# Looking up sixteen small embedding fields by one-hot matmuls instead of seven, with a rearranged start

## The chip, the core and the metric

One core of a Trainium2 chip runs the whole program. The metric is device time in microseconds of one execution. TensorE (PE) multiplies matrices, VectorE (DVE) and ScalarE (ACT) work elementwise, GpSimd (POOL) issues the gathers, SyncE (SP) issues the other transfers.

## The reference

There are 2048 rows. Each row has 40 categorical ids; id number f picks one row of 32 numbers from table f. For each of the 780 pairs of fields (i < j) the reference forms one number, x_i · B_ij · x_j, with a 32x32 matrix B_ij of its own. The 780 numbers and 16 dense ones go through three layers: 796 to 512 (relu), 512 to 256 (relu), 256 to 1.

```python
e = stack([tbl_f[ids[:, f]] for f in range(40)])            # 2048 x 40 x 32
z = einsum('bpd,pde,bpe->bp', e[:, i], B, e[:, j])          # 780 pairs
h = relu(concat([z, dense_ctx]) @ W_top1 + b_top1)
h = relu(h @ W_top2 + b_top2)
y = h @ W_top3
```

Sixteen of the tables have 1000 or 1250 rows; the others have 12,500 or 125,000.

## The kernel before

**Blocks, chunks, cycles.** The rows go through in five blocks of 256, 512, 512, 512 and 256 rows (`ROWS`). Within a block the 40 fields stand in ten chunks of four fields: `x_T` holds a chunk as 4 x 32 partitions by rows of the block, and there are 13 such slots. A unit is a pair of chunks (a, J) with J >= a; there are 55 units, a from 9 down to 0. A cycle is one unit in a block of 512 rows, and up to two units in a block of 256 rows, so the blocks begin at cycles 0, 32, 87, 142 and 197 of 229. Chunk number c of a block (chunk 9 - c of the fields) is first used at unit 0, 1, 3, 6, 10, 15, 21, 28, 36, 45.

**A cycle.** `project(g)` (L547) multiplies the chunk's four fields by their B matrices on PE into `U` (three slots, each of two banks; a cycle takes two slots). `multiply(g, h)` (L472) on DVE multiplies each half by `x_T` into `prod`. `sum_up(g)` (L570) on PE adds the 32 products of a pair by a matmul with `select` into `bank_z`. On PE the order in iteration g of the main loop (L625) is: `project(g+1)`, `sum_up(g-1)`, the small jobs of `MISC_AT[g]`, the turns of `TURN_AT[g]`. On DVE it is: both halves of `multiply(g)`, then the one-hots for the jobs of iteration g+1. Each engine works strictly in this order.

**How fields get into x_T.** Two ways.
- Gather: POOL issues one indirect DMA for each field and each 128 rows (`L348`), in the order of `TURNS`, into one of `R_SLOTS` = 12 slots of `rows`; PE turns the chunk (`turn`, L536) by matmuls with the identity into a `U` slot, ACT copies it to `x_T` (`keep_turn`). A turn stands three cycles ahead of the chunk's first use (two in block 0). 33 fields are gathered: 528 DMAs, 66 in a block of 256 rows and 132 in a block of 512.
- Look-up: seven small tables (`LOOKED`) stay in SBUF as three bf16 pieces that add up to the f32 value (`tabs`; `split_tabs`: ACT rounds, DVE subtracts, ACT rounds, DVE subtracts). A look `(o, q)` is made of ten parts. For each part DVE makes a one-hot of the ids (`one_hot`, L462, four buffers, `ONES`), and PE multiplies it with the pieces (`look`, L508: 3 pieces x the fields of the group, each field in its own 32 columns of the array) into the bank `misc`; ACT copies the result to `x_T` (`keep_look`). Group 0 is all of chunk 9 (36 to 39), group 1 is 0, 2 and 3 of chunk 0.

The ids that the one-hots compare with go through PE (transposed), ACT (f16), a store to DRAM (`idx_rows`) and a broadcast load to 125 partitions (`load_wide`, on SP).

**The layers** of block o-1 run within block o as small jobs on PE (`mlp`, L594): four results of seven parts, two of four parts, one of two parts. `misc` is one bank, so a job begins when ACT has copied the one before it out. `shares(o)` (L126) writes by hand how many cycles each job gets. In a block of 512 rows (o >= 1) it is, in order:

```python
7 cycles x 4 (mlp 0-3), 8 (look (o, 1)), 4, 4, 1 (mlp 4-6), 8 (look (o + 1, 0))   # 53 of 55 cycles
```

In block 0, look (0, 0) runs before the loop, look (0, 1) at cycles 16 to 19 and look (1, 0) at cycles 25 to 28, with 3, 2, 3 and 2 parts to a cycle.

**SP's order at the start:** ids; tables of group 0; W of chunks 0 and 1; the id store; W 2; both id broadcasts; W 3; tables of group 1; dense; W 4 to 9; the layers' weights; then the later broadcasts.

Of the kernel before, what the change touches and what calls it, by code (L numbers as in the profile page):

```python
# [12 lines left out]
P = 128  # L13
# [88 lines left out]

KC, KP = 10, 125
LOOKED = [36, 37, 38, 39, 0, 2, 3]
GROUPS = [(9, [36, 37, 38, 39]), (0, [0, 2, 3])]
VOCAB = {36: 1250, 37: 1250, 38: 1000, 39: 1000, 0: 1000, 2: 1250, 3: 1250}
GATHERED = [[f for f in range(CF) if CF * a + f not in LOOKED] for a in CHUNK_OF_STEP]
GROUP_OF_STEP = {CHUNK_OF_STEP.index(a): q for q, (a, _) in enumerate(GROUPS)}
# [7 lines left out]
JOBS = [("look", 0, 0)]  # L116
# [43 lines left out]
U_USERS = []  # L160
# [6 lines left out]
X_SLOTS, R_SLOTS, P_SLOTS, Z_SLOTS, ONES = 13, 12, 6, 10, 4  # L167
# [6 lines left out]
def turned_with(slot, n):  # L174

    return sum((ROWS[o] // P) * len(GATHERED[c]) for o, c in TURNS[:n + 1] if TURN[(o, c)] % R_SLOTS == slot)


def dlrm_tower(nc, dense_ctx, ids, tables, W_top1, b_top1, W_top2, b_top2, W_top3, bil, out):
    with ExitStack() as ctx:  # L180
# [6 lines left out]
        def sem(name):  # L187
# [6 lines left out]
        idx_wide = [sb(f"idx_wide{q}", [KP, len(fs), NB], F16) for q, (_, fs) in enumerate(GROUPS)]  # L194
# [20 lines left out]
        y = sb("y", [1, NB])  # L215
        dense = sb("dense", [P, SUBS, CF, DIM])
# [43 lines left out]
        def _(sp):  # L260
# [74 lines left out]
        def _(pool):  # L335
# [19 lines left out]
        def _(act):  # L355
            def split_tabs(q):
                cols = group_cols(q)
                act.wait_ge(tabs_landed[q], 16 * len(GROUPS[q][1]))
                nc.scalar.activation(tabs[:, cols, 0, :], stage[:, cols, :], ACT.Copy).then_inc(hi_split, 1)  # L359
                act.wait_ge(rest_made, q + 1)  # L360
                nc.scalar.activation(tabs[:, cols, 1, :], rest[:, cols, :], ACT.Copy).then_inc(mid_split, 1)
# [10 lines left out]
            def keep_turn(o, c):  # L372
                n, N = TURN[(o, c)], ROWS[o]
                at = 2 * (U_USE[("turn", o, c)] % U_SLOTS)
                if o * CHUNKS + c >= X_SLOTS:
                    act.wait_ge(multiplied, last_use(o * CHUNKS + c - X_SLOTS))
                act.wait_ge(turned, n + 1)
                lo, hi = DIM * GATHERED[c][0], DIM * GATHERED[c][-1] + DIM
                nc.scalar.activation(x_T[lo:hi, x_slot(o, CHUNK_OF_STEP[c]), 0:N], U[lo:hi, at, 0:N], ACT.Copy  # L379
                                     ).then_inc(turn_kept, 1)  # L380

            def keep_look(o, q):
                N, (J, fs) = ROWS[o], GROUPS[q]
                n = o * CHUNKS + CHUNK_OF_STEP.index(J)
                if n >= X_SLOTS:
                    act.wait_ge(multiplied, last_use(n - X_SLOTS))
                act.wait_ge(ones_used, LOOK_PART[(o, q, KC - 1)] + 1)
                if q == 1:
                    nc.scalar.activation(x_T[0:DIM, x_slot(o, J), 0:N], misc[0:DIM, 0:N], ACT.Copy)
                    last = nc.scalar.activation(x_T[2 * DIM:, x_slot(o, J), 0:N], misc[2 * DIM:, 0:N], ACT.Copy)  # L390
                else:
                    last = nc.scalar.activation(x_T[:, x_slot(o, J), 0:N], misc[:, 0:N], ACT.Copy)
                last.then_inc(misc_kept, 1)

            def keep_mlp(o, j, bank):
# [7 lines left out]
                else:  # L403
                    if o:
# [29 lines left out]
        def _(dve):  # L434
            nc.vector.memset(stage[:], 0.0).then_inc(stage_zeroed, 1)
# [234 lines left out]
```

## Time and profile before

| | us |
|---|---|
| median of 3 runs (lowest, highest) | 786.67 (785.63, 787.37) |
| the profiled execution | 788.48 |
| its span on the core | 786.7 |
| PE busy | 706.0 (90%) |
| DVE busy | 564.7 (72%) |
| POOL busy | 511.8 (65%) |
| ACT busy | 76.2 (10%) |

The span is the time from the first to the last instruction that the profiler recorded on the core; the execution's own time has some 2 us around it. An engine's busy share is a mean over stages with different limits. In the rows below, an instruction's idle time in brackets is what its engine sat idle before it, with what ended the wait.

### The profile page before, as it was taken

How to read it: one execution, taken by the hardware profiler on the slowest of the kernel's cores; microseconds unless marked ns; L12 is line 12 of the kernel's file. 1: busy time of each engine (PE TensorE's matmuls, PEld its weight loads, DVE VectorE, ACT ScalarE, POOL GpSimd, SP SyncE). 2: the span in 40 equal slices, each digit the busy share in tenths (PEclk: the TensorE clock that was granted, in tenths of full speed). 3: DMA queues.
4: the chain of work that ended last, by engine and by line, in shares of the span. 5: the costliest groups of instructions: out<-in, count | busy, mean ns of one | idle time of the engine just before them, and what ended most of it. 6: DMA issues, size and time to landing. Idle time of an engine off the chain costs nothing.

```text
span 786.7 us, 18185 instructions
## 1 busy us (share of the span) xinstructions
PE 706.0 (90%) x7942; PEld 274.5 (35%) x7942; DVE 564.7 (72%) x584; ACT 76.2 (10%) x136; POOL 511.8 (65%) x535
## 2 busy tenths in 40 slices
PE   2587678958899999999999999999999999998988
PEld 1344444422232332332223233322233234444445
DVE  3657777636689889667789888677788797557660
ACT  2100010100000110110000100000001000110111
POOL 6777777777777777777777777777777777200000
PEclk8669999978999999999999999999999999999999
DMA  4974212100101101200111101100001001000000
GB/s 85 134 97 105 42 29 41 16 14 14 15 14 15 33 15 20 36 15 13 15 15 22 25 14 27 17 15 15 14 14 24 14 15 16 8 2 2 2 2 2
DMA packets 61369, 20.30 MB, mean 26 GB/s; under 512 B 46348, under 2 KB 60485, under 8 KB 61291
## 3 DMA queue, kind: packets, MB, share of 16 engines
q0 software_dynamic: 16896, 8.68, 8.5%
q1 hardware_dynamic: 44395, 10.46, 7.3%
q8 instruction: 63, 1.03, 0.6%
q14 instruction: 15, 0.12, 0.1%
HBM read 19.07 MB, written 0.04 MB: 24 GB/s over the span
## 4 chain that ended last, share of the span: by engine, by line
PE 60%; POOL 20%; issue 10%; DVE 9%; DMA 1%; ACT 0%; DVEq 0%
PE U L564 22%; POOL rows L348 20%; PE bank_z L581 17%; PE misc L611 14%; DVE prod L485 8%; PE misc L519 3%; PE U L542 3%; PE U L611 2%; DVE ones L469 1%; DMA idx<-in_ids 0%; PE bank_z L589 0%; DMA rows<-in_tbl,idx 0%; DVEq L478 0%; ACT h L402 0%; ACT y L406 0%
## 5 line engine op out<-in xcount | busy, mean ns | idle before, releaser
L485 DVE TENSOR_TENSOR prod<-U,x_T 128x1024 f32<-128x1024 f32 (+1 forms) x458 | 500.1, 1134 | 172.7 <-PE U L564 172.4
L348 POOL DMA_INDIRECT rows<-in_tbl,idx x528 | 510.9, 968 | 163.8 <-issue 160.3
L564 PE MATMUL U<-x_T,W 32*128 32x512 f32 (+1 forms) x2116 | 261.1, 556 | 48.6 <-DVE prod L485 43.7
L581 PE MATMUL bank_z<-prod,select 128*32 128x512 f32 (+1 forms) x2100 | 240.6, 527 | 0.0
L564 PEld LDWEIGHTS U<-x_T,W 32*128 32x128 f32 x2116 | 97.4, 188 | 170.2 <-DVE prod L485 107.0
L611 PE MATMUL misc<-z,W 128*32 128x512 f32 (+1 forms) x952 | 125.5, 533 | 0.0
L581 PEld LDWEIGHTS bank_z<-prod,select 128*32 128x32 f32 x2100 | 48.5, 109 | 158.4 <-DVE prod L485 85.0
L519 PE MATMUL misc<-ones,tabs 125*32 125x512 bf16 (+1 forms) x1050 | 71.7, 349 | 10.8 <-DVE ones L469 10.8
L469 DVE TENSOR_SCALAR ones<-idx_wide,row_of 125x2048 bf16<-125x2048 f16 (+3 forms) x100 | 60.1, 623 | 16.4 <-PE misc L519 13.6
L542 PE MATMUL U<-ident,rows 128*32 128x128 f32 x1056 | 47.4, 287 | 14.1 <-DMA rows<-in_tbl,idx 14.1
L611 PEld LDWEIGHTS misc<-z,W 128*32 128x32 f32 x952 | 35.7, 111 | 59.7 <-issue 56.0
L519 PEld LDWEIGHTS misc<-ones,tabs 125*32 125x32 bf16 x1050 | 36.8, 101 | 53.3 <-issue 36.7
L542 PEld LDWEIGHTS U<-ident,rows 128*32 128x32 f32 x1056 | 36.5, 115 | 33.4 <-issue 27.5
L379 ACT ACTIVATE x_T<-U 128x512 f32<-128x512 f32 (+3 forms) x45 | 22.9, 510 | 237.7 <-PE U L542 232.9
L369 ACT ACTIVATE z<-bank_z 128x512 f32<-128x512 f32 (+1 forms) x35 | 17.9, 512 | 252.1 <-PE bank_z L581 228.6
L611 PE MATMUL misc<-h,W 128*32 128x512 f32 (+3 forms) x272 | 37.8, 539 | 0.0
L399 ACT ACTIVATE h<-misc,b 128x512 f32<-128x512 f32 (+1 forms) x17 | 10.6, 624 | 82.8 <-PE misc L611 82.8
L611 PEld LDWEIGHTS misc<-h,W 128*32 128x32 f32 (+1 forms) x272 | 10.1, 108 | 21.6 <-issue 20.5
L611 PE MATMUL U<-z,W 128*32 128x256 f32 x168 | 11.5, 379 | 0.0
L402 ACT ACTIVATE h<-misc,b 128x512 f32<-128x512 f32 (+1 forms) x8 | 5.1, 634 | 45.1 <-PE misc L611 45.1
L619 PE MATMUL U<-ident,idx_f 128*7 128x128 f32 x32 | 4.9, 328 | 5.0 <-DVE idx_f L442 5.0
L456 DVE TENSOR_TENSOR prod<-prod,tabs 128x1280 f32<-128x1280 f32 (+1 forms) x2 | 2.7, 1326 | 8.1 <-ACT tabs L359 8.1
(35 smaller groups left out, 60.1 us busy)
## 6 DMA issues: line engine op xcount, KB each, us to landing
rows<-in_tbl,idx POOLq DMA_INDIRECT x528, 2.4
idx_wide<-idx_rows SPq DMA_DIRECT2D x3, 500.0 KB
idx_wide<-idx_rows SPq DMA_DIRECT2D x3, 375.0 KB
prod<-in_tbl SPq DMA_DIRECT2D x4, 156.2 KB
W<-in_W_top SPq DMA_DIRECT2D x1, 512.0 KB
idx_wide<-idx_rows SPq DMA_DIRECT2D x2, 250.0 KB
prod<-in_tbl SPq DMA_DIRECT2D x3, 125.0 KB
idx_wide<-idx_rows SPq DMA_DIRECT2D x2, 187.5 KB
```

The source lines that it names most:

```text
L348: nc.gpsimd.indirect_dma_start(out=rows[:, n % R_SLOTS, t, f, :], out_offset=None, in_=tables[field][:, :], in_offset=bass.IndirectOffsetO ...
L369: nc.scalar.activation(z[:, at % Z_SLOTS, 0:ROWS[o]], bank_z[:, 0:ROWS[o]], ACT.Copy).then_inc(z_kept, 1)
L379: nc.scalar.activation(x_T[lo:hi, x_slot(o, CHUNK_OF_STEP[c]), 0:N], U[lo:hi, at, 0:N], ACT.Copy).then_inc(turn_kept, 1)
L399: done = nc.scalar.activation(h1[:, j, 0:N], bank[:, 0:N], ACT.Relu, bias=b1[:, j:j + 1])
L402: done = nc.scalar.activation(h2[:, m, 0:N], bank[:, 0:N], ACT.Relu, bias=b2[:, m:m + 1])
L469: nc.vector.tensor_scalar(ones[:, n % ONES, 0:len(fs), 0:N], idx_wide[q][:, :, 0:N], row_of[0:KP, k:k + 1], None, ALU.is_equal).then_inc(o ...
L485: last = nc.vector.tensor_tensor(prod[:, (2 * g + h) % P_SLOTS, 0:R, m * N:(m + n) * N].rearrange("p r (m n) -> p r m n", m=n), U[:, at:at ...
L519: last = nc.tensor.matmul(misc[f * DIM:(f + 1) * DIM, 0:N], tabs[0:KP, LOOKED.index(field), part, k * DIM:(k + 1) * DIM], ones[:, n % ONES ...
L542: last = nc.tensor.matmul(U[f * DIM:(f + 1) * DIM, at, t * P:(t + 1) * P], rows[:, n % R_SLOTS, t, f, :], ident[:], start=True, stop=True, ...
L564: last = nc.tensor.matmul(U[:, at + r % 2, m * N:(m + 1) * N], W[r * DIM:(r + 1) * DIM, at_W:at_W + P], x_T[r * DIM:(r + 1) * DIM, x_slot( ...
L581: last = nc.tensor.matmul(bank_z[r * DIM:(r + 1) * DIM, 0:N], sel, prod[:, (2 * g + r // 2) % P_SLOTS, r % 2, m * N:(m + 1) * N], start=(k ...
L611: last = nc.tensor.matmul(res, lhs, rhs, start=(t == 0), stop=(t == depth - 1), skip_group_check=True)
```

## The change

Sixteen fields are looked up, in four groups of four: `[36-39]`, `[0, 9, 2, 3]`, `[28, 30, 34, 27]`, `[16, 24, 22, 23]`. Groups 2 and 3 are looked up in blocks 0 and 1 only; group 0 is not looked up in block 0, where chunk 9 is gathered. So the gathers fall from 528 to 472: block 0 has 56, block 1 has 96, the blocks of 512 after it have 128 each, the last has 64. The looks by block are 3, 4, 2, 2, 2, and all have four fields.

- The jobs are placed anew. Block 0: looks (0, 2) and (0, 3) before the loop, (0, 1) at cycles 5 to 9 with two parts each, (1, 0) at cycles 18 to 21 and (1, 2) at 22 to 25 with 3, 2, 3, 2 parts. Block 1: look (1, 3) at cycles 32 to 35 with 3, 2, 3, 2 parts, then layers of 5 cycles each and look (1, 1) in six cycles. Blocks 2 and 3: layers of 6 cycles for seven parts and 3 for four, look (o, 1) in six cycles, look (o + 1, 0) in eight, and ten cycles without a job at the end. Block 4: 18 cycles with jobs (25 before).
- Tables of groups 2 and 3 are split before the loop. The splits of groups 1 and 0 are single instructions of ACT and DVE within cycles 1 to 10.
- `idx_wide` is two buffers in turn for all groups; the broadcasts of the third and later looks wait on SP until two looks before them are made.
- `R_SLOTS` is 6 (12 before). The transposed ids of block 0 go first, in a store of their own.
- A chunk of which fields are missing is copied by one ACT instruction for each run of fields; looks of groups 1, 2 and 3 end in 3, 4 and 3 copies.
- DVE clears W1 before the splits instead of after the first one-hots; SP loads dense after the W of all chunks.

```diff
+GROUPS = [[36, 37, 38, 39], [0, 9, 2, 3], [28, 30, 34, 27], [16, 24, 22, 23]]
+LOOKS = [[2, 3, 1]] + [[0, 2, 3, 1] if o <= 1 else [0, 1] for o in range(1, BLOCKS)]
+GATHERED = [[[f for f in range(CF) if CF * a + f not in LOOKED_IN[o]] for a in CHUNK_OF_STEP] for o in range(BLOCKS)]
...
-    found = [(("mlp", o - 1, j), ZT, 7) for j in range(H1 // P)] if o else [(None, 0, 28)]
-    found.append((("look", o, 1), KC, 8))
-    found += [(("mlp", o - 1, j), MLP_DEPTH[j], w) for j, w in ((4, 4), (5, 4), (6, 1))] if o else [(None, 0, 9)]
-    return found + ([(("look", o + 1, 0), KC, 8)] if o + 1 < BLOCKS else [])
+    if o:
+        wide = 3 in LOOKS[o]
+        found = [(("mlp", o - 1, j), ZT, 5 if wide else 6) for j in range(H1 // P)]
+        found[2:2] = [(("look", o, 1), KC, 6)]
+        found = [(("look", o, 3), KC, 4)][:wide] + found
+        found += [(("mlp", o - 1, j), MLP_DEPTH[j], w) for j, w in ((4, 3), (5, 3), (6, 1))]
+    else:
+        found = [(None, 0, 10), (("look", o, 1), KC, 9), (None, 0, 15)]
+    return found + ([(("look", o + 1, q), KC, 8) for q in (0, 2) if q in LOOKS[o + 1]] if o + 1 < BLOCKS else [])
...
-X_SLOTS, R_SLOTS, P_SLOTS, Z_SLOTS, ONES = 13, 12, 6, 10, 4
+X_SLOTS, R_SLOTS, P_SLOTS, Z_SLOTS, ONES = 13, 6, 6, 10, 4
...
             sp.wait_ge(stage_zeroed, 1)
-            load_tabs(0)
+            load_tabs(2)
+            load_tabs(3)
             sp.wait_ge(W_zeroed, 1)
             load_W(0)
+            sp.wait_ge(idx_T_made, 1)
+            sp.dma_start(idx_rows[:, 0:ROWS[0]], idx_T[:, 0:ROWS[0]]).then_inc(first_stored, 16)
             load_W(1)
...
+            load_W(4)
+            load_wide(2)
+            load_wide(3)
+            sp.wait_ge(stage_zeroed, 2)
             load_tabs(1)
+            load_W(5)
+            load_tabs(0)
+            for c in range(6, CHUNKS):
+                load_W(c)
...
+            split_at = {1: (split_hi, 1), 4: (split_mid, 1), 6: (split_hi, 0), 9: (split_mid, 0)}    # ACT, by g
...
+            split_at = {2: (split_rest, 1), 5: (split_low, 1), 7: (split_rest, 0), 10: (split_low, 0)}   # DVE
             for g in range(G):
                 multiply(g, 0)
                 multiply(g, 1)
+                if g in split_at:
+                    split, q = split_at[g]
+                    split(q)
...
+            for o, c in TURN_AT[-2]:
+                turn(o, c)
+            for q in LOOKS[0][:2]:
+                for k in range(KC):
+                    look(0, q, k)
```

## Rows read from the trace of the kernel before

**Rows 1.** Stretches: start:end, length, busy PE PEld DVE ACT POOL, clock, DMA share, GB/s.
```profile
0.00:20.00 20.00, 4.92 (x32) 3.31 (x32) 7.42 (x23) 5.58 (x4) 12.92 (x19) 0.86 0.45 86
20.00:40.00 20.00, 10.56 (x182) 8.06 (x186) 13.24 (x17) 3.04 (x5) 15.73 (x15) 0.67 1.05 133
160.00:180.00 20.00, 12.04 (x108) 4.40 (x108) 7.61 (x7) 1.67 (x3) 15.12 (x17) 0.70 0.09 14
```
**Rows 2.** Timeline of DVE, block 1: start us, us, instruction, in brackets the idle time.
```profile
156.12 1.82 DVE L485 TENSOR_TENSOR prod<-U,x_T 128x1024 f32<-128x1024 f32 x2 [1.38 <-PE U L564]
158.72 2.36 DVE L485 TENSOR_TENSOR prod<-U,x_T 128x1024 f32<-128x1024 f32 x2 [0.78 <-PE U L564]
...
177.21 1.82 DVE L485 TENSOR_TENSOR prod<-U,x_T 128x1024 f32<-128x1024 f32 x2 [10.92 <-PE U L564]
181.94 2.36 DVE L485 TENSOR_TENSOR prod<-U,x_T 128x1024 f32<-128x1024 f32 x2 [2.91 <-PE U L564]
...
195.34 1.82 DVE L485 TENSOR_TENSOR prod<-U,x_T 128x1024 f32<-128x1024 f32 x2 [3.23 <-PE U L564]
...
217.31 1.82 DVE L485 TENSOR_TENSOR prod<-U,x_T 128x1024 f32<-128x1024 f32 x2 [6.59 <-PE U L564]
220.83 2.35 DVE L485 TENSOR_TENSOR prod<-U,x_T 128x1024 f32<-128x1024 f32 x2 [1.69 <-PE U L564]
```
**Rows 3.** Timeline of DVE: cycles 85 (no job), 158 (one part), 221 (two parts).
```profile
314.85 2.36 DVE L485 TENSOR_TENSOR prod<-U,x_T 128x1024 f32<-128x1024 f32 x2 [0.25 <-PE U L564]
...
542.18 2.36 DVE L485 TENSOR_TENSOR prod<-U,x_T 128x1024 f32<-128x1024 f32 x2 [0.57 <-PE U L564]
...
746.09 2.36 DVE L485 TENSOR_TENSOR prod<-U,x_T 128x1024 f32<-128x1024 f32 x2 [1.45 <-PE U L564]
```
**Rows 4.** Timeline of DVE, look (2, 0) within block 1, cycles 80 and 81.
```profile
299.69 2.34 DVE L485 TENSOR_TENSOR prod<-U,x_T 128x1024 f32<-128x1024 f32 x2
...
303.28 2.34 DVE L485 TENSOR_TENSOR prod<-U,x_T 128x1024 f32<-128x1024 f32 x2
```
**Rows 5.** Timelines of PE, POOL and DVE at the start of the program.
```profile
20.72 5.38 PE L519 MATMUL misc<-ones,tabs 125*32 125x256 bf16 x120 [10.80 <-DVE ones L469]
...
34.52 0.94 POOL L348 DMA_INDIRECT rows<-in_tbl,idx  x1 [0.30 <-issue]
...
59.50 3.29 DVE L485 TENSOR_TENSOR prod<-U,x_T 128x1024 f32<-128x1024 f32 x4 [0.66 <-PE U L564]
```
**Rows 6.** Groups by shape, DVE and ACT: count | busy us, mean ns | idle before.
```profile
L469 DVE TENSOR_SCALAR ones<-idx_wide,row_of 125x2048 bf16<-125x2048 f16 x30 | 22.5, 772 | 5.7 <-PE misc L519 5.7
L469 DVE TENSOR_SCALAR ones<-idx_wide,row_of 125x1536 bf16<-125x1536 f16 x30 | 18.6, 638 | 0.0
L469 DVE TENSOR_SCALAR ones<-idx_wide,row_of 125x1024 bf16<-125x1024 f16 x20 | 9.8, 513 | 3.5 <-DMA idx_wide<-idx_rows 2.8 <-PE misc L519 0.6
L456 DVE TENSOR_TENSOR prod<-prod,tabs 128x1280 f32<-128x1280 f32 x1 | 1.5, 1492 | 7.1 <-ACT tabs L359 7.1
L379 ACT ACTIVATE x_T<-U 128x256 f32<-128x256 f32 x16 | 6.1, 382 | 68.4 <-PE U L542 68.4
```
**Rows 7.** Timeline of DVE, looks in block 0, from cycle 16 and from cycle 26.
```profile
82.22 2.33 DVE L485 TENSOR_TENSOR prod<-U,x_T 128x1024 f32<-128x1024 f32 x2
...
98.81 2.36 DVE L485 TENSOR_TENSOR prod<-U,x_T 128x1024 f32<-128x1024 f32 x2 [0.26 <-PE U L564]
...
120.65 0.75 DVE L469 TENSOR_SCALAR ones<-idx_wide,row_of 125x2048 bf16<-125x2048 f16 x1 [3.98 <-PE misc L519]
121.31 2.35 DVE L485 TENSOR_TENSOR prod<-U,x_T 128x1024 f32<-128x1024 f32 x2
...
125.78 1.27 DVE L485 TENSOR_TENSOR prod<-U,x_T 128x512 f32<-128x512 f32 x2
...
129.46 0.75 DVE L469 TENSOR_SCALAR ones<-idx_wide,row_of 125x2048 bf16<-125x2048 f16 x1 [1.75 <-PE misc L519]
130.12 2.35 DVE L485 TENSOR_TENSOR prod<-U,x_T 128x1024 f32<-128x1024 f32 x2
```

More of the change, by code:

```diff
@@ L103, with runs, looked_runs @@
 KC, KP = 10, 125
[L104 to L108, printed above, removed]
+GROUPS = [[36, 37, 38, 39], [0, 9, 2, 3], [28, 30, 34, 27], [16, 24, 22, 23]]
+LOOKED = [f for fs in GROUPS for f in fs]
+VOCAB = {0: 1000, 24: 1000, 30: 1000, 34: 1000, 38: 1000, 39: 1000, 2: 1250, 3: 1250, 9: 1250, 16: 1250,
+         22: 1250, 23: 1250, 27: 1250, 28: 1250, 36: 1250, 37: 1250}
+LOOKS = [[2, 3, 1]] + [[0, 2, 3, 1] if o <= 1 else [0, 1] for o in range(1, BLOCKS)]
+LOOKED_IN = [[f for q in LOOKS[o] for f in GROUPS[q]] for o in range(BLOCKS)]
+GATHERED = [[[f for f in range(CF) if CF * a + f not in LOOKED_IN[o]] for a in CHUNK_OF_STEP] for o in range(BLOCKS)]
+REACH = [4, 1, 2, 1]
+def runs(places):
+    found = []
+    for p in places:
+        if found and p == found[-1][1] + 1 and p - found[-1][0] < REACH[found[-1][0]]:
+            found[-1][1] = p
+        else:
+            found.append([p, p])
+    return found
+def looked_runs(q):
+    found = []
+    for s, field in enumerate(GROUPS[q]):
+        J, f = divmod(field, CF)
+        if (found and found[-1][0] == J and found[-1][1] + found[-1][3] == f
+                and found[-1][3] < min(REACH[found[-1][1]], REACH[found[-1][2]])):
+            found[-1][3] += 1
+        else:
+            found.append([J, f, s, 1])
+    return found
 MLP_DEPTH = [ZT] * (H1 // P) + [H1 // P] * (H2 // P) + [H2 // P]
 RESULTS = len(MLP_DEPTH)
-JOBS = [("look", 0, 0)]
+JOBS = [("look", 0, q) for q in LOOKS[0][:2]]
 MISC_AT = {g: [] for g in range(-1, G)}
@@ L174, in turned_with @@
 def turned_with(slot, n):
-    return sum((ROWS[o] // P) * len(GATHERED[c]) for o, c in TURNS[:n + 1] if TURN[(o, c)] % R_SLOTS == slot)
+    return sum((ROWS[o] // P) * len(GATHERED[o][c]) for o, c in TURNS[:n + 1] if TURN[(o, c)] % R_SLOTS == slot)
 def dlrm_tower(nc, dense_ctx, ids, tables, W_top1, b_top1, W_top2, b_top2, W_top3, bil, out):
@@ L551, in project @@
                 if ks[0] == FIRST_UNIT[c]:
-                    if GATHERED[c]:
+                    if GATHERED[o][c]:
                         pe.wait_ge(turn_kept, TURN[(o, c)] + 1)
-                    if c in GROUP_OF_STEP:
-                        pe.wait_ge(misc_kept, JOB[("look", o, GROUP_OF_STEP[c])] + 1)
+                    for q in LOOKS[o]:
+                        if any(f // CF == a for f in GROUPS[q]):
+                            pe.wait_ge(misc_kept, JOB[("look", o, q)] + 1)
                     if o == 0:
@@ L572, in sum_up @@
                 N, t = ROWS[o], ks[0] // UPT
-                if ks[0] % UPT == 0 and g:
+                if g == 0:
+                    pe.wait_ge(misc_kept, JOB[("look", 0, LOOKS[0][1])] + 1)
+                elif ks[0] % UPT == 0:
                     pe.wait_ge(z_kept, o * ZT + t)
@@ L617, in _ @@
             pe.wait_ge(idx_f_made, 1)
-            for t in range(BATCH // P):
-                last = nc.tensor.matmul(U[0:NL, t // SUBS, t % SUBS * P:(t % SUBS + 1) * P], idx_f[:, t, :], ident[:],
+            first = ROWS[0] // P
+            for t in range(first):
+                last = nc.tensor.matmul(misc[0:NL, t * P:(t + 1) * P], idx_f[:, t, :], ident[:], start=True, stop=True,
+                                        skip_group_check=True)
+            last.then_inc(idx_T_full, 1)
+            for t in range(first, BATCH // P):
+                at, row = (t - first) % SUBS, 2 + (t - first) // SUBS
+                last = nc.tensor.matmul(U[0:NL, row, at * P:(at + 1) * P], idx_f[:, t, :], ident[:],
                                         start=True, stop=True, skip_group_check=True)
             last.then_inc(idx_T_full, 1)
-            for k in range(KC):
-                look(0, 0, k)
+            for o, c in TURN_AT[-2]:
+                turn(o, c)
+            for q in LOOKS[0][:2]:
+                for k in range(KC):
+                    look(0, q, k)
+            pe.wait_ge(idx_T_made, 2)
             pe.wait_ge(constants, 1)
```

209 lines of the change are left out of this document (119 added, 90 removed).

## The prediction

> **What bounds the kernel now.** I read the stretches first, then the timeline of DVE cycle by cycle. The stretches [rows 1] show two regimes at the start: from 20 to 40 us the DMA engines are full (share 1.05, 133 GB/s), while from 160 to 180 us PE is busy 12.0 of 20 us at a mean clock of 0.70, with POOL at 15.1 us: POOL issues one gather every 1.25 us, 16 in 20 us, and PE waits for it. The timeline of block 1 [rows 2] gives the price. After an ordinary turn DVE sits idle 1.38 us and in the cycle after it 0.78 us. After three turns it sits idle 10.92, 3.23 and 6.59 us, and 2.91 and 1.69 us in the cycles after the first and the third, because matmuls restart at the lower of TensorE's two levels (1.2 instead of 2.4 GHz). The excess is 9.54 + 2.13 + 1.85 + 5.21 + 0.91 = 19.6 us. After that no turn waits for a gather: 528 gathers x 1.25 us end far before the last block does.
>
> From there PE and DVE run in step, because three U slots let neither get more than a cycle ahead. A cycle without a job takes 2.36 us of DVE and 0.25 us of idle = 2.61 us; with one layer part of 512 rows 2.36 + 0.57 = 2.93 us, PE full; with two such parts 2.36 + 1.45 = 3.81 us [rows 3]. So a part is 0.88 us of PE, a cycle's own PE work 2.05 us, and in a cycle without a job PE loses 0.56 us that no later cycle gets back. One-hots are DVE time on top: look (2, 0) has a two-part cycle of 3.59 us with no idle on DVE at all [rows 4].
>
> **The change, part by part.** All sums are changes against the profiled execution (span 786.7 us, the execution 788.48 us); that execution lies 1.8 us above the median of the timed runs, so I add the change to the median, 786.67.
>
> *Gathers of blocks 0 and 1.* 162 gathers stand ahead of chunk 3 of block 1 now, 120 will: 42 x 1.25 = 52 us sooner. The three waits of rows 2 go: **-19.6 us**. Nothing comes in their place: the next ones stand as far ahead (148 gathers by chunk 1 of block 1 instead of 194), and half the `rows` slots still lets POOL run six chunks ahead, about 20 us each, while the densest part of a block uses five chunks in 15 cycles of 2.6 to 2.9 us, all of them gathered before it begins. Bounds: -21 (a small wait in block 0 as well) and -15 (some half-clock stretches elsewhere stay).
>
> *The start, up to cycle 7, which begins at 59.50 us now* [rows 5]. The looks before the loop take 20 parts instead of 10, behind the turn of chunk 9, whose eighth gather is issued near 14 us and lands near 17.5. At 5.38 us for ten parts [rows 5] they end near 28.5. DVE no longer clears W1 there, so cycles 0 and 1 follow at once, several microseconds sooner. Then two things hold it up: the turn of chunk 6 needs the 22nd gather, issued at 34.52 [rows 5], and the split of group 1 within cycles 1 and 2 needs tables that SP issues only behind the broadcast which waits for the 20th one-hot: near 30 us, landed near 37 (my estimate, from the full DMA stretch). ACT holds its copies, DVE its multiplies behind that split; I get cycle 4 near 42 us. Three cycles of 2.61 us, the split's second half (1.49 us [rows 6]), six one-hots of 0.5 us, a turn and some half-clock matmuls lead to cycle 7 near 56: **-3.5 us**. Bounds: -9 if nothing waits, +4 if the tables land 8 us later.
>
> *Look (0, 1).* Now cycles 16 to 19 take 98.81 - 82.22 = 16.6 us [rows 7] where four cycles without a job take 10.4. With three parts to a cycle the third one-hot waits for a buffer that PE frees only behind its own work for the next cycle, so the engines take turns. With two parts to a cycle and four buffers that wait is gone; a cycle costs two one-hots (about 0.8 us, overlapped) less the 0.25 idle. Five cycles of 0.55 us, of which 1.2 us fall after cycle 7: 1.2 - 6.2 = **-5.0 us** (-6 to -3).
>
> *Splits.* Two of the four DVE instructions of 1.49 us [rows 6] fall after cycle 7: 2 x (1.49 - 0.25) = **+2.5 us** (0 to +3); nothing on DVE covers them.
>
> *Looks (1, 2) and (1, 3)*, both new, 512 rows, four fields, four cycles of 3, 2, 3, 2 parts. The nearest rows are look (1, 0): cycles of 4.47 and 4.34 us [rows 7] instead of 2.61. With 1.8 us a cycle, 2 x 4 x 1.8 = **+14.4 us**. Bounds: one-hots alone, 10 x 0.62 (from the 3.59 us of [rows 4]) less four idles of 0.25, give 5.2 each (+10.4); 1.3 times the value taken, since a first cycle can start behind three uncovered one-hots, gives +18.7. Look (1, 0) itself moves to cycles without the half-clock stretch: its wait of 3.98 us becomes one like the 1.75 [rows 7], **-2.2 us** (-2.2 to 0). In block 1 their place is made by the next part.
>
> *Layers in fewer cycles.* Block 1 (parts of 256 rows, half as long): a cycle with two parts is like one with one part of 512 rows, 2.93 instead of 2.61; there are ten: **+3.2 us**. Blocks 2 and 3: seven parts in six cycles and a free one cost 5 x 2.93 + 3.81 + 2.61 = 21.07 instead of 7 x 2.93 = 20.51 us; four in three likewise: 0.56 x 6 jobs x 2 blocks = **+6.7 us**. Block 4: seven cycles more without a job, 7 x 0.56 us, and its look in three cycles, about 0.5: **+4.4 us**. Lower bound 0 for all three (a rival below), upper 1.3 times.
>
> *The fourth field of group 1.* On PE it stands in columns of the array that were idle. On DVE a one-hot takes 772 instead of 638 ns [rows 6]: 1.3 us a look of 512 rows, and six cycles instead of eight cover 0.5 us less: 1.8 x 3 = **+5.4 us** (0 to 7).
>
> *At nothing or nearly:* the second copies by ACT (382 ns each [rows 6]) follow a turn by a cycle or more in blocks 1 to 4; in block 0 `project` waits for them, partly paid by fewer matmuls in the turn, **+0.4 us**. The later broadcasts wait on SP with dozens of cycles to spare; nothing but id, dense and result transfers is queued behind them. The layers' weights are issued some 5 us later, 40 us before their first use.
>
> Sum: -19.6 - 3.5 - 5.0 + 2.5 + 14.4 - 2.2 + 0.4 + 3.2 + 6.7 + 4.4 + 5.4 = **+6.7 us**, 793.4 us.
>
> *A rule weighed.* From 20 to 40 us the DMA share is 1.05, and from 0 to 20 it is 0.45 at 86 GB/s [rows 1]. The Trainium skill, page "DMA: Bandwidth & Descriptors", section "Issuing engines are not separate DMA queues", says that transfers started by any engine end up on the same 16 DMA engines and interleave. By it the added table loads and broadcasts would push back the gathers that the start waits for; that result is the third rival, priced from rows there. No row of before shows the two streams apart.
>
> **The rivals.**
> 1. *The bunched layers cost nothing: faster.* If PE could use the idle of a free cycle for a crowded one beside it, blocks would be bound by total PE work, and the terms 3.2 + 6.7 + 3.9 would vanish: 793.4 - 13.8 = 779.6 us. It decides when a cycle of two parts and the free ones behind it average 2.93 us and not 3.81 and 2.61. For it: layer jobs are all known early. Against: the steady 2.61 us of cycles without a job, with PE idle within them [rows 3].
> 2. *No change:* the start reaches cycle 7 at 52 us, and the looks cost their lower bound: 4.0 and 4.0 us less than in the sum, 785.4 us. For it: both bounds are mechanisms without a wait.
> 3. *The start is late: slower still.* The change moves 1.3 MB more of tables, 0.3 MB more of broadcasts for block 0, and a 0.5 MB broadcast that was later, within the first 45 us. At 133 GB/s [rows 1] 2.1 MB are 16 us of full DMA; the stretch to 20 us has about 20 x (133 - 86) = 0.9 MB of room, so 8 to 9 us remain, which gathers, W and the tables of group 1 share: 801 us.
> 4. *The gathers still bind,* POOL being stopped by the six slots: the 19.6 us stay, 813 us. Against: the turn six places earlier is always done cycles before POOL needs its slot.
>
> **How the numbers follow.** Forecast 0.51, rival 1 0.18, rival 2 0.14, rival 3 0.13, rival 4 0.04. 0.2% is 1.6 us, about what a measurement of this kernel can tell from no change. Faster by more: rival 1, 0.18. Within: rival 2, 0.14. Slower: forecast, rivals 3 and 4, 0.68. The forecast's own range, its bounds taken half together, is 788.5 to 798; the range for all reaches to rival 3 above and to most of the way to rival 1 below, 781 to 802.
>
> **What would show each step.** In the trace after: no idle before a turn in block 1 ended by a gather; cycle 32 at about 140 us as now; block 2 beginning 7 to 10 us sooner than now; cycles of 3.8 us in blocks 2 and 3, ten in a row of 2.61 at their end, and each of these blocks 5 us longer than before. Wrong would be: blocks 2 to 4 as long as before (rival 1), cycle 7 after 60 us (rival 3), idle on PE ended by a gather after 150 us (rival 4).

## The result: slower by 2%

| us | before | after |
|---|---|---|
| median (lowest, highest) | 786.96 (785.63, 788.85), 8 runs | 801.88 (800.02, 805.28), 8 runs |
| the profiled execution, its span | 788.48, 786.7 | 805.08, 803.3 |
| PE, DVE, POOL busy | 706.0, 564.7, 511.8 | 717.0, 592.3, 468.0 |

The ratio is 1.0196 [1.0172, 1.0221]: +14.9 us by the medians, where +6.7 was forecast. Between the two profiled executions it is +16.6 us; the profiled execution of the kernel after is one of its slowest. By the first multiply of a cycle on DVE the 16.6 us divide so (forecast: the terms of the sum that fall in the stage; of the +5.4 for the fourth field, 1.8 stand for each of looks (1, 1), (2, 1) and (3, 1), the first of them in block 1):

| stage | forecast | measured | length before and after; in the last row, each block's difference |
|---|---|---|---|
| up to cycle 7 | -3.5 | +3.2 | 59.50, 62.74 |
| cycles 7 to 32 | -5.0 + 2.5 + 7.2 - 2.2 + 0.4 = +2.9 | +9.2 | 81.33, 90.52 |
| block 1 | -19.6 + 7.2 + 3.2 + 1.8 = -7.4 | -9.1 | 179.95, 170.87 |
| blocks 2 to 4 | 6.7 + 4.4 + 3.6 = +14.7 | +13.3 | 4.5, 5.0, 3.8 |

The two stages in block 0 are 6.7 and 6.3 us worse than forecast, and the blocks after it are 3.1 us better in all.

**The waits for gathers are gone.** PE's wait for gathers in the kernel after (what waited, for what; us in total, times, longest):

```profile
PE U L633 <- DMA rows<-in_tbl,idx: 9.7, 1, 9.7
```

The one wait for a gather left is the first turn, at 20.8 us. Cycles 40, 45 and 51, with the three long waits of [rows 2], took 13.28, 5.59 and 8.95 us; now they take 3.74, 3.74 and 3.89. With cycles 41 and 52, which restarted slowly, they took 36.1 us and now take 16.7: 19.4 us less, for 19.6 forecast. In block 1 every turn begins 52 us or more after POOL issued its last gather.

**The start.** SP, ACT and DVE of the kernel after (start, duration; in brackets the idle time before, and what ended it):

```profile
28.77 3.04 SPq L325 DMA_DIRECT2D idx_wide<-idx_rows  x2
31.86 5.28 SPq L316 DMA_DIRECT2D h<-in_tbl  x4
```
```profile
46.07 1.27 ACT L413 ACTIVATE tabs<-h 125x1280 bf16<-125x1280 f32 x1 [9.37 <-DMA h<-in_tbl]
47.36 0.76 ACT L436 ACTIVATE x_T<-U 32x256 f32<-32x256 f32 x2
```
```profile
26.66 4.86 DVE L547 TENSOR_SCALAR ones<-idx_wide,row_of 125x1024 bf16<-125x1024 f16 x12 [0.15 <-PE misc L610]
...
47.37 1.49 DVE L533 TENSOR_TENSOR h<-h,tabs 125x1280 f32<-125x1280 f32 x1 [5.99 <-ACT tabs L413]
```

The tables of group 1 are issued from 31.9 us, right behind the broadcast that waits for the 20th one-hot (the last of the twelve, made at 31.5 us). The four issues take 5.3 us, to 37.1 us, and the last table lands 8.9 us after that, at 46 us, not 37. ACT works in order and waits before its split (46.07), DVE waits for ACT, and the copies of the next turn (47.36) stand behind the split on ACT: cycle 4 begins at 52.1 us, not 42. Cycles 4 to 6 then take 10.6 us, where the prediction allowed 14, so cycle 7 is 6.7 us later than forecast and not 10.

**The looks of block 0.** DVE in two pairs of look cycles of the kernel after:

```profile
115.28 0.75 DVE L547 TENSOR_SCALAR ones<-idx_wide,row_of 125x2048 bf16<-125x2048 f16 x1 [3.84 <-PE misc L610]
115.94 2.35 DVE L563 TENSOR_TENSOR prod<-U,x_T 128x1024 f32<-128x1024 f32 x2
118.21 1.60 DVE L547 TENSOR_SCALAR ones<-idx_wide,row_of 125x2048 bf16<-125x2048 f16 x2
120.17 0.75 DVE L547 TENSOR_SCALAR ones<-idx_wide,row_of 125x2048 bf16<-125x2048 f16 x1 [0.35 <-PE misc L610]
120.83 2.35 DVE L563 TENSOR_TENSOR prod<-U,x_T 128x1024 f32<-128x1024 f32 x2
123.10 0.75 DVE L547 TENSOR_SCALAR ones<-idx_wide,row_of 125x2048 bf16<-125x2048 f16 x1
125.06 0.75 DVE L547 TENSOR_SCALAR ones<-idx_wide,row_of 125x2048 bf16<-125x2048 f16 x1 [1.21 <-PE misc L610]
```

In look cycles a one-hot waits for PE's look to give a buffer back (L610), and the multiplies come behind it: 120.83 - 115.94 = 4.89 us a cycle. Twice the wait is longer (2.73 us before the one-hot that precedes cycle 19, 3.84 here). There PE runs at the lower of its two levels after it had itself waited for DVE, 2.09 and 2.12 us: the granted clock is 0.50 from 98.4 to 100.6 us and 0.52 from 113.0 to 115.5 us, and 1.00 from 104 to 107 us. The same 16 matmuls of L656 take 2.11 us at 98.49 and 1.16 at 104.90; those of L675 take 1.94 us at 112.02 and 1.07 at 106.00.

```profile
98.49 2.11 PE L656 MATMUL U<-x_T,W 32*128 32x256 f32 x16 [2.09 <-DVE prod L563]
...
104.90 1.16 PE L656 MATMUL U<-x_T,W 32*128 32x256 f32 x16 [0.79 <-DVE prod L563]
106.00 1.07 PE L675 MATMUL bank_z<-prod,select 128*32 128x256 f32 x16
...
110.92 1.16 PE L656 MATMUL U<-x_T,W 32*128 32x256 f32 x16 [2.12 <-DVE prod L563]
112.02 1.94 PE L675 MATMUL bank_z<-prod,select 128*32 128x256 f32 x16
```

The cycles of looks (1, 0) and (1, 2), 18 to 25, take 40.6 us; at the value taken, 2.61 + 1.8 us, they would be 35.3 (some 1.1 us of the difference is a turn that lengthens cycle 20).

**Blocks 2 to 4** show what was forecast: crowded cycles as in [rows 3] (3.78 us from 522.85 to 526.63, where DVE's idle time is 1.42 us; without the second part this cycle took 2.92 us before), and free ones of 2.60 us, ten in a row at the end of block 3.

```profile
522.85 2.36 DVE L563 TENSOR_TENSOR prod<-U,x_T 128x1024 f32<-128x1024 f32 x2 [0.57 <-PE U L656]
526.63 2.36 DVE L563 TENSOR_TENSOR prod<-U,x_T 128x1024 f32<-128x1024 f32 x2 [1.42 <-PE U L656]
...
648.53 2.36 DVE L563 TENSOR_TENSOR prod<-U,x_T 128x1024 f32<-128x1024 f32 x2 [0.25 <-PE U L656]
651.14 2.36 DVE L563 TENSOR_TENSOR prod<-U,x_T 128x1024 f32<-128x1024 f32 x2 [0.25 <-PE U L656]
```

### The profile page after: what moved, and what is told of

Its sections match the earlier page's. It is cut to its first block, busy times and chain, and to the rows that moved or that the text cites. A ratio compares the mean times of both kernels' runs of the same rounds, so it can differ in the third digit from the quotient of the medians.

```text
span 803.3 us, 19043 instructions
## 1 busy us (share of the span) xinstructions
PE 717.0 (89%) x8340; PEld 283.5 (35%) x8340; DVE 592.3 (74%) x628; ACT 97.1 (12%) x173; POOL 468.0 (58%) x479
## 4 chain that ended last, share of the span: by engine, by line
PE 69%; DVE 19%; issue 6%; DMA 3%; SPq 1%; ACT 0%; DVEq 0%
PE U L656 28%; PE bank_z L675 17%; DVE prod L563 16%; PE misc L705 14%; PE misc L610 5%; DVE ones L547 3%; PE U L633 2%; PE U L705 2%; DMA h<-in_tbl 1%; SPq L316 1%; DMA idx_wide<-idx_rows 1%; DMA idx_rows<-idx_T 1%; PE bank_z L683 0%; SPq L309 0%; DVE z L533 0%
## 5 line engine op out<-in xcount | busy, mean ns | idle before, releaser
L403 POOL DMA_INDIRECT rows<-in_tbl,idx x472 | 467.1, 990 | 222.1 <-issue 141.1
L656 PE MATMUL U<-x_T,W 32*128 32x512 f32 (+1 forms) x2116 | 256.4, 547 | 67.7 <-DVE prod L563 64.3
L675 PE MATMUL bank_z<-prod,select 128*32 128x512 f32 (+1 forms) x2100 | 239.0, 524 | 0.0
L656 PEld LDWEIGHTS U<-x_T,W 32*128 32x128 f32 x2116 | 96.4, 186 | 193.0 <-DVE prod L563 129.3
L705 PE MATMUL misc<-z,W 128*32 128x512 f32 (+1 forms) x952 | 119.2, 530 | 0.0
L675 PEld LDWEIGHTS bank_z<-prod,select 128*32 128x32 f32 x2100 | 48.5, 109 | 155.6 <-DVE prod L563 80.6
L547 DVE TENSOR_SCALAR ones<-idx_wide,row_of 125x2048 bf16<-125x2048 f16 (+1 forms) x130 | 81.6, 661 | 22.6 <-PE misc L610 19.4
L610 PE MATMUL misc<-ones,tabs 125*32 125x512 bf16 (+1 forms) x1440 | 86.0, 356 | 1.4 <-DVE ones L547 1.4
L610 PEld LDWEIGHTS misc<-ones,tabs 125*32 125x32 bf16 x1440 | 44.6, 101 | 49.0 <-issue 28.0
L436 ACT ACTIVATE x_T<-U 128x512 f32<-128x512 f32 (+5 forms) x59 | 29.6, 502 | 222.4 <-PE U L633 190.4
L633 PE MATMUL U<-ident,rows 128*32 128x128 f32 x944 | 43.0, 278 | 9.7 <-DMA rows<-in_tbl,idx 9.7
L633 PEld LDWEIGHTS U<-ident,rows 128*32 128x32 f32 x944 | 34.7, 112 | 26.1 <-issue 11.5
L455 ACT ACTIVATE h<-misc,b 128x512 f32<-128x512 f32 (+1 forms) x17 | 10.6, 624 | 116.9 <-PE misc L705 116.9
L447 ACT ACTIVATE x_T<-misc 32x512 f32<-32x512 f32 (+5 forms) x30 | 15.3, 511 | 71.4 <-PE misc L610 71.2
L705 PEld LDWEIGHTS misc<-h,W 128*32 128x32 f32 (+1 forms) x272 | 9.7, 108 | 22.0 <-issue 20.8
L705 PE MATMUL U<-z,W 128*32 128x256 f32 x168 | 11.5, 379 | 0.0
L705 PEld LDWEIGHTS U<-z,W 128*32 128x32 f32 x168 | 6.9, 110 | 2.7
```

The costliest lines, as they stand in the source:

```text
L403: nc.gpsimd.indirect_dma_start(out=rows[:, n % R_SLOTS, t, f, :], out_offset=None, in_=tables[field][:, :], in_offset=bass.IndirectOffsetO ...
L436: last = nc.scalar.activation(x_T[lo:hi, x_slot(o, CHUNK_OF_STEP[c]), 0:N], U[lo:hi, at, 0:N], ACT.Copy)
L447: last = nc.scalar.activation(x_T[f * DIM:(f + count) * DIM, x_slot(o, J), 0:N], bank[s * DIM:(s + count) * DIM, 0:N], ACT.Copy)
L455: done = nc.scalar.activation(h1[:, j, 0:N], bank[:, 0:N], ACT.Relu, bias=b1[:, j:j + 1])
L547: nc.vector.tensor_scalar(ones[:, n % ONES, :, 0:N], idx_wide[:, w % 2, :, 0:N], row_of[0:KP, k:k + 1], None, ALU.is_equal).then_inc(ones_ ...
L610: last = nc.tensor.matmul(bank[s * DIM:(s + 1) * DIM, 0:N], tabs[0:KP, CF * q + s, part, k * DIM:(k + 1) * DIM], ones[:, n % ONES, s, 0:N] ...
```

## The experiments

Three edits of the changed kernel, each for one cause, and then all of them.

**e1: the tables earlier.**

```diff
             load_W(2)
+            sp.wait_ge(stage_zeroed, 2)
+            load_tabs(1)
             load_W(3)
...
             load_wide(3)
-            sp.wait_ge(stage_zeroed, 2)
-            load_tabs(1)
```

> The changed kernel with one move on SP: the four table loads of group 1 stand right behind the weights of chunk 2, ahead of the id store and of the broadcast that waits for the 20th one-hot. Theory (SP's order sets the start): the tables land before 37 us instead of 46.1, ACT's copy no longer waits 9.4 us, cycle 2 shrinks from 9.8 to about 3 us, cycle 7 begins near 57 instead of 62.7 and the time falls by 5 to 6 us, to 796 to 797. Rival (the 16 DMA engines are full, the order is indifferent): the tables or the gathers land as late as now, another wait takes the place, and the time stays within 2 us of 801.9.

796.33 us, 5.6 less; cycle 7 begins at 55.86 us, 6.9 sooner. The rows of the tables and of the split there:

```profile
20.99 2.21 SPq L316 DMA_DIRECT2D h<-in_tbl  x4
...
35.18 1.27 ACT L413 ACTIVATE tabs<-h 125x1280 bf16<-125x1280 f32 x1
```

ACT comes to its split at 35.18 us and waits for nothing. From cycle 7 to 32 it takes 90.58 us, as in the kernel after (90.52): the gain is whole and stays. SP's order was the cause. The rival, by which the order is indifferent because the DMA engines are full, falls; in the kernel after they were not full while the tables were on their way (the columns are those of [rows 1]):

```profile
31.86:46.07 14.21, 7.02 (x103) 3.93 (x92) 5.74 (x6) 2.63 (x8) 10.77 (x12) 1.00 0.62 123
```

The DMA share is 0.62 here, against 1.05 in the full stretch. What held the last table for 8.9 us between its issue and its landing is not shown.

**e2: two parts to a cycle.**

```diff
-        found = [(("look", o, 3), KC, 4)][:wide] + found
+        found = [(("look", o, 3), KC, 5)][:wide] + found
...
-        found = [(None, 0, 10), (("look", o, 1), KC, 9), (None, 0, 15)]
+        found = [(None, 0, 10), (("look", o, 1), KC, 9), (None, 0, 13)]
-    ... (("look", o + 1, q), KC, 8) ...
+    ... (("look", o + 1, q), KC, 8 if o else 10) ...
```

> The changed kernel with looks (1,0), (1,2) and (1,3) in five cycles of two parts each instead of four cycles of 3, 2, 3, 2. Theory (with three parts DVE waits for a one-hot buffer that PE frees only behind its own work, and the engines take turns): cycles of a look fall from 4.9 to about 3.6 us, 15 of 3.6 instead of 12 of 4.9 and 3 of 2.6, the time falls by 10 to 14 us, to 788 to 792. Rival (the one-hots' own DVE time is the price, 30 of them either way): the same 30 one-hots cost the same, at most 5 us less, 797 or more.

790.37 us, 11.5 less. Its one-hots on DVE:

```profile
109.55 2.33 DVE L564 TENSOR_TENSOR prod<-U,x_T 128x1024 f32<-128x1024 f32 x2
111.81 1.40 DVE L548 TENSOR_SCALAR ones<-idx_wide,row_of 125x2048 bf16<-125x2048 f16 x2
113.13 2.34 DVE L564 TENSOR_TENSOR prod<-U,x_T 128x1024 f32<-128x1024 f32 x2
115.40 1.40 DVE L548 TENSOR_SCALAR ones<-idx_wide,row_of 125x2048 bf16<-125x2048 f16 x2
```

No bracket is left: DVE has no idle time, and a cycle is 3.58 us. PE's clock in this stage, in the kernel after and here (stretch, its length, busy us and instructions of PE, PEld, DVE, ACT, POOL; then PEclk, DMA share, GB/s):

```profile
92.00:118.00 26.00, 19.91 (x282) 10.71 (x278) 18.21 (x20) 0.77 (x2) 20.21 (x20) 0.87 0.28 57
```
```profile
92.00:118.00 26.00, 24.40 (x408) 13.68 (x404) 25.94 (x30) 1.75 (x4) 20.20 (x20) 1.00 0.37 74
```

**f2: a fifth one-hot buffer**, with the placement of the changed kernel.

```diff
-X_SLOTS, R_SLOTS, P_SLOTS, Z_SLOTS, ONES = 13, 6, 6, 10, 4
+X_SLOTS, R_SLOTS, P_SLOTS, Z_SLOTS, ONES = 13, 6, 6, 10, 5
...
-        idx_T = sb("idx_T", [NL, BATCH], F16)
...
+        idx_T = z[0:NL, 5:ZT, :].bitcast(F16).rearrange("p s n -> p (s n)")
```

> The changed kernel with five one-hot buffers instead of four (room: the transposed ids lie in two z slots that are not yet in use), looks still in four cycles of 3, 2, 3, 2 parts. Theory (what is dear is the wait of the third one-hot for a buffer): with five, no one-hot waits for PE, a pair of look cycles takes 4.2 + 3.6 us by DVE's work instead of 9.8, the time falls by 9 to 14 us, to 788 to 793. Rival (three parts in one cycle are dear in themselves, by PE's work or their place): within 3 us of 801.9.

790.09 us, as with two parts. Three one-hots in a row, with no wait:

```profile
115.04 2.34 DVE L563 TENSOR_TENSOR prod<-U,x_T 128x1024 f32<-128x1024 f32 x2
117.30 2.06 DVE L547 TENSOR_SCALAR ones<-idx_wide,row_of 125x2048 bf16<-125x2048 f16 x3
119.28 2.34 DVE L563 TENSOR_TENSOR prod<-U,x_T 128x1024 f32<-128x1024 f32 x2
```

A pair of cycles takes 3.82 + 4.25 us, where it took 9.78. Two different ways round the same buffer wait give the same time: the wait is the cause, not the three parts. In the profiled executions cycles 7 to 32 are 13.4 us (e2) and 10.8 us (f2) shorter than in the kernel after, more than the 6.3 us by which this stage missed its forecast.

**e3: the layers spread again.** The ten `z` slots forbid it where look (o, 1) stands between the second and third layer result (fields of group 1 are needed in chunk 2 now, at cycle 28 of a block): the results would end after the slot of `z` that they free is wanted. An eleventh slot takes the room of `y`, which moves into `h2`, with its wait.

```diff
-        found = [(("mlp", o - 1, j), ZT, 5 if wide else 6) for j in range(H1 // P)]
-        found[2:2] = [(("look", o, 1), KC, 6)]
+        found = [(("mlp", o - 1, j), ZT, 6 if wide else 7) for j in range(H1 // P)]
+        found[2:2] = [(("look", o, 1), KC, 6 if wide else 8)]
...
-        found += [(("mlp", o - 1, j), MLP_DEPTH[j], w) for j, w in ((4, 3), (5, 3), (6, 1))]
+        found += [(("mlp", o - 1, j), MLP_DEPTH[j], w) for j, w in ((4, 4), (5, 4), (6, 1))]
...
-X_SLOTS, R_SLOTS, P_SLOTS, Z_SLOTS, ONES = 13, 6, 6, 10, 4
+X_SLOTS, R_SLOTS, P_SLOTS, Z_SLOTS, ONES = 13, 6, 6, 11, 4
...
-        y = sb("y", [1, NB])
+        y = h2[0:1, 0, :]
...
```

> The changed kernel with the layers spread again: a job of seven parts in seven cycles (six in block 1), one of four parts in four, look (o,1) in eight. It needs an eleventh z slot, whose room comes from the result's own buffer. Theory (a crowded cycle costs 3.81, a free one 2.61 us, and PE gets nothing back): blocks 2 and 3 about 3.4 us shorter each, block 4 some 4 us, block 1 about 2 us, the time falls by 10 to 13 us, to 789 to 792. Rival 1 of the prediction (bunched layers cost nothing): within 2 us of 801.9.

791.46 us, 10.4 less: blocks 2, 3 and 4 are 4.1, 4.5 and 4.2 us shorter, block 1 is as long as it was (171.24 and 170.87 us), where 2 us were expected. The free cycles at the end of blocks 2 and 3 are used up, and a part of a layer stands alone in its cycle again, as in cycles 127 and 128 here:

```profile
448.17 2.36 DVE L563 TENSOR_TENSOR prod<-U,x_T 128x1024 f32<-128x1024 f32 x2 [0.57 <-PE U L656]
451.10 2.36 DVE L563 TENSOR_TENSOR prod<-U,x_T 128x1024 f32<-128x1024 f32 x2 [0.57 <-PE U L656]
```

**e4: all three edits.**

> The three edits together: tables of group 1 earlier, three looks at two parts to a cycle, layers spread. Theory: the gains lie in different stages (cycles 1 to 7; 17 to 36; the blocks from 1 on) and add up, 26 to 31 us, so 771 to 776 us, 1.4 to 2% faster than the kernel before. Rival (the looks of blocks 0 and 1 themselves cost what the gathers did): not below 785.

771.67 us, ratio to the kernel before 0.9809 [0.9789, 0.9829]. The single gains are 5.6 + 11.5 + 10.4 = 27.5 us, together 30.2. Blocks 2, 3 and 4 stand at 171.04, 168.37 and 105.70 us, before at 170.60, 167.91 and 106.19: there, the fourth field of group 1 and its copies cost 0.4 us in all, with the layers as thin as before.

The next runs ask what the two new groups are worth.

**f1: the kernel before, with thinner looks** (`KC, 8 if o else 10` for looks (0, 1) and (1, 0)).

> The kernel before with the looks (0,1) and (1,0) of block 0 in five cycles of two parts instead of four of 3, 2, 3, 2. Theory (in the kernel before the gathers set the end of block 1): block 0 ends 4 to 7 us sooner, the three waits for gathers in block 1 grow by the same, and the time stays within 2 us of 787. Rival (the gather waits are an offset of their own, not a supply that binds): the 4 to 7 us come through, 780 to 783.

786.7 us, 0.9996 [0.9981, 1.001]. Block 0 ends 9.8 us sooner (131.02 and 140.83 us), more than the 4 to 7 expected, and block 1 is 8.6 us longer. PE's turns in block 1 that waited for a gather, in the kernel before and here:

```profile
173.15 1.94 PE L542 MATMUL U<-ident,rows 128*32 128x128 f32 x32 [7.88 <-DMA rows<-in_tbl,idx]
193.08 1.08 PE L542 MATMUL U<-ident,rows 128*32 128x128 f32 x32 [2.00 <-DMA rows<-in_tbl,idx]
213.25 1.94 PE L542 MATMUL U<-ident,rows 128*32 128x128 f32 x32 [3.56 <-DMA rows<-in_tbl,idx]
```
```profile
153.32 1.94 PE L542 MATMUL U<-ident,rows 128*32 128x128 f32 x32 [9.42 <-DMA rows<-in_tbl,idx]
173.29 1.94 PE L542 MATMUL U<-ident,rows 128*32 128x128 f32 x32 [6.76 <-DMA rows<-in_tbl,idx]
193.26 1.94 PE L542 MATMUL U<-ident,rows 128*32 128x128 f32 x32 [3.94 <-DMA rows<-in_tbl,idx]
```

A fourth turn waits 0.99 us here, at 234.15 us; the waits of block 1 are 21.1 us in all, 13.4 before. The turns at 173 and 193 us begin at the same moments in both, 20 us apart, 16 gathers at 1.25 us: POOL sets them, whatever PE and DVE do before.

**f3 and f4: fewer looks in block 1**, on top of the three edits: `LOOKS[1] = [0, 2, 1]` and `[0, 1]`.

> The kernel with all three edits, but in block 1 only one of the two new groups is looked up: look (1,3) is left out and its four fields are gathered, 16 gathers or 20 us of POOL more, all before the turn of step 5. In the run with three edits the turns of block 1 stand 30 to 41 us behind the issue of their last gather, so 9 us remain at step 5. Theory: no wait for a gather comes back, the look's five cycles of about 0.9 us more go, less 1 us for the turns: 3 to 4.5 us less, 767 to 769. Rival (the gathers' landing or POOL's slots bind sooner than their issue says): waits come back, 772 or more.

762.16 us, 0.9666 [0.9647, 0.9685]: the fastest of all, better than the theory by 5. No wait for a gather came back in block 1. Look (1, 3) cost more than its one-hots: cycles 32 to 38 go from 26.3 to 20.5 us, since PE had also waited 2.0 us for ACT's copies of that look; and without look (1, 3) the layers of block 1 get seven cycles to a job of seven parts, 2.7 us more.

> The same with neither of the two new groups looked up in block 1: 32 gathers or 40 us of POOL more than with three edits. Theory (supply): the block is up to 9 us shorter and the turns of steps 3 to 6 fall behind their gathers by 4, 10, 16 and 16 us, so that a total wait of 16 to 20 us comes back and 9 to 10 us of looks go: 778 to 783. Rival (gathers have more room than that): 763 to 768.

774.96 us, 0.9822 [0.9794, 0.985], 3 below the theory. Two waits came back in block 1:

```profile
165.50 1.93 PE L634 MATMUL U<-ident,rows 128*32 128x128 f32 x32 [4.70 <-DMA rows<-in_tbl,idx]
...
185.62 1.93 PE L634 MATMUL U<-ident,rows 128*32 128x128 f32 x32 [4.17 <-DMA rows<-in_tbl,idx]
```

They cost cycles of 10.09 and 9.56 us for 2.61 and 3.74, and 2.0 us in the cycle after the second: 15 us, against 16 to 20 expected. In this profiled execution (778.38 us, 3.4 above the median) cycle 7 begins at 62.35 us, in f3 at 55.04, behind the gathers of the third turn, which does not wait in f3:

```profile
38.79 1.07 PE L634 MATMUL U<-ident,rows 128*32 128x128 f32 x8 [6.17 <-DMA rows<-in_tbl,idx]
```

A later start leaves less to wait in block 1, where POOL sets the turns, so the 15 us hold for this execution alone. By the medians one group in block 1 is 12.8 us faster than none and 9.5 us faster than two: none leaves POOL behind, and two give it 30 us of room that nothing uses.

**g2: the changed kernel with both groups in block 0 only**, no other edit; without look (1, 3), `shares` gives a job of seven parts in block 1 six cycles instead of five.

> The changed kernel, with the two new groups looked up in block 0 only: looks (1,2) and (1,3) are left out, their fields gathered in block 1 (32 gathers, 40 us of POOL); nothing else edited. In the changed kernel the turns of block 1 stand 50 to 60 us behind the issue of their last gather. Theory (supply): the looks' cycles fall from 37.5 to 21 us, some 16 us; with 40 us more of gathers the slack of about 55 us is used up to within a few us, so a wait of 0 to 6 us returns: 786 to 792. Rival (gathers bind as in the kernel before, nothing is gained): 798 or more.

789.41 us, 1.0033 [1.002, 1.0046]: 12.5 us less, within the 786 to 792 expected. PE's waits for a gather in block 1 are 1.85 and 1.68 us.

**g1: looks (1, 0) and (1, 2) thinner still**, beside f3 once more.

```diff
-        found = [(None, 0, 10), (("look", o, 1), KC, 9), (None, 0, 13)]
+        found = [(None, 0, 10), (("look", o, 1), KC, 9), (None, 0, 2)]
-    ... (("look", o + 1, q), KC, 8 if o else 10) ...
+    ... (("look", o + 1, q), KC, 8 if o else 16 if q else 17) ...
```

> The kernel with three edits and without look (1,3), and looks (1,0) and (1,2) thinned once more: nine cycles each of one part, two in the first, in place of five cycles of two. Theory (a one-hot of 0.62 us first fills the 0.25 us that DVE idles in a free cycle; thinner looks fill more of them): a cycle with one part takes 2.98 us, one with two 3.6, a free one 2.61, so the 20 parts cost 16 x 0.37 + 2 x 0.98 = 7.9 instead of 10 x 1.0 us, 2 us less, about 760. Rival (each part costs its one-hot wherever it lies): the same as the run without look (1,3), 762.

> The kernel with three edits and without look (1,3) once more, beside the thinner looks on one chip: 762 us by its first timing (ratio 0.967).

765.13 us (0.9721 [0.9705, 0.9736]) beside 762.43 (0.9692 [0.9663, 0.9722]): no gain; 765.13 misses both its theory (760) and its rival (762). The undisturbed cycles with one part do take 2.92 to 3.02 us. But look (1, 0) now begins beside the split of group 0, and the broadcast for look (1, 2) is wanted before it lands:

```profile
65.53 1.48 DVE L539 TENSOR_TENSOR tabs<-z,tabs 125x1280 bf16<-125x1280 f32 x1
...
77.88 2.36 DVE L564 TENSOR_TENSOR prod<-U,x_T 128x1024 f32<-128x1024 f32 x2 [5.02 <-PE U L657]
...
99.65 1.42 DVE L548 TENSOR_SCALAR ones<-idx_wide,row_of 125x2048 bf16<-125x2048 f16 x2 [1.77 <-DMA idx_wide<-idx_rows]
```

Cycles 10 to 12 take 14.6 us (10.5 in f3), 19 to 21 take 14.1 (11.0). PE came 5 us late to cycle 13: it had waited 3.25 us for DVE, which stood at the split and two one-hots (65.53 to 68.27 us); then it ran at the lower level (granted clock 0.50 from 70 to 73 us), with two parts of the look (2.79 us at 72.49) and a turn ahead of that cycle's matmuls.

## Why the prediction was right in direction and wrong in size

- *Gathers of blocks 0 and 1, -19.6:* right, and for the reason given. The five cycles of the waits are 19.4 us shorter; f1 shows that POOL's supply, not PE or DVE, set the end of block 1 before, and f4 and g2 show what comes back with 32 gathers.
- *The start, -3.5:* wrong, the first failed step. Its sentence "near 30 us, landed near 37" allowed 7 us from the issue of the tables of group 1 to their landing. The 20th one-hot let SP go on at 31.5 us, four issues took 5.3 us (2.2 us where they stand ahead of the broadcasts, in e1), and the last table landed 8.9 us later, at 46.1 us. The bound "+4 if the tables land 8 us later" had the price: +3.2 measured. With the tables earlier cycle 7 begins at 55.9 us, and the forecast was 56, in part by luck: cycle 4 begins at 45.3 us there and not near 42, and cycles 4 to 6 are that much shorter than allowed.
- *Looks (1, 2), (1, 0), "1.8 us a cycle" and "-2.2":* wrong, the second failed step. The 1.8 was read against 2.61 us from the cycles of 4.47 and 4.34 us in [rows 7], but these two are short without a job: the second multiplies one unit, not two (128x512 at 125.78). In g2, where no job stands there, cycles 26 and 27 take 2.27 and 2.07 us. So the rows cost 2.2 and 2.3 us a cycle, and that is what the look cycles after cost: 4.89 - 2.61 = 2.28. For the eight cycles in block 0 this makes 3.8 us. The rest is the clock. The step says that look (1, 0) moves away from the half-clock stretch. It made a new one: with 3, 2, 3, 2 parts for eight cycles on end, PE and DVE wait for each other through four buffers, and cycles 18 and 20 fall to the lower level (6.40 and 7.52 us, the second with a turn, for 4.89), some 3 us. For look (0, 1) the prediction says that the third one-hot's wait goes with two parts to a cycle; it took the wait into the price of the new looks and did not ask whether they need it. e2 and f2 put this wait with all that hangs on it at 11.5 and 11.8 us.
- *Layers in fewer cycles, 6.7 + 4.4:* right. e3 measures 12.8 us for blocks 2 to 4; it also gives look (o, 1) its eight cycles back, which the sum counts at 0.5 us a look under the fourth field, so 12.1 us were forecast for the same. Rival 1 falls. Block 1's 3.2 us were not found by spreading it one cycle thinner, but 2.7 us came back with seven cycles to a job (f3).
- *The fourth field, +5.4:* too high. Without the six cycles it is 1.3 us a look, 2.6 us in blocks 2 and 3; e4 leaves 0.4 us. What paid for the longer one-hot was not taken apart: a turn of chunk 2 has a field less to do as well.
- *Rivals:* 3 named the stage (tables of group 1 late; cycle 7 after 60 us, as its sign says) and, by chance, nearly the time, 801: the start missed by 6.7 us, and the looks, which it leaves as they are, by as much. Its cause, DMA engines that are full, is not borne out by e1, nor by the share of 0.62. Behind it stands the Trainium skill, page "DMA: Bandwidth & Descriptors", section "Issuing engines are not separate DMA queues", by which transfers started by any engine run on the same 16 DMA engines and interleave. The traces agree so far: at the start, with SP's loads under way, a gather that PE waits for lands 6.7 us (f3, the turn at 41.51 us) and 7.4 us (f4, the turn at 38.79) after POOL issued it, in block 1 of the kernel before 1.5 us (the turn at 173.15). In the kernel after no turn but the first waited for a gather; the 6.7 us of its start went to the place of the tables in SP's order, as e1 shows. Rival 4 falls with the waits of block 1; against the sentence on it, POOL did stop for one of the six slots, but from 498 us on, and no turn waited for that. Rival 2 falls with both its bounds: cycle 7 begins at 62.7 us and not at 52, and the looks cost more than the value taken, not their lower bound.

## What to carry to other kernels

Work that is taken off a supply (here 42 gathers) is worth only what the supply was late; the rest is room that costs. See how far ahead of its use each item now is, and take back what is dear. Where a producer is asked for more items in two successive cycles than it has buffers, price the cycle as the two engines in turn, and look for a lower clock of PE on top: five for four buffers waited here, four for four (e2) and five for five (f2) did not. Read what a job costs against the same cycle without the job, not against the usual one. A load's place on one queue is priced by the waits and issues ahead of it, its own issue, and the time to its landing.

## Not expected of the hardware

SP's issue of the same four loads took 2.21 us in one place (e1) and 5.28 in another (the kernel after); single ones of them took from 0.31 to 2.76 us.
